# The attention branch's bias times gate moved from VectorE to GpSimd

**Profile.** The page is one execution under the profiler, slowest core; times in us unless marked ns, Lnnn a source line. Parts: engine busy times, 40 slices in busy tenths (PEclk is TensorE's granted clock), DMA queues, the critical chain, the costliest instruction groups (busy, mean ns, idle before and its releaser), DMA issues.

```text
span 2042.8 us, 27068 instructions
## 1 busy us (share of the span) xinstructions
PE 1893.8 (93%) x9078; PEld 910.9 (45%) x9078; DVE 1573.8 (77%) x2467; ACT 1116.5 (55%) x1754; POOL 428.6 (21%) x439
## 2 busy tenths in 40 slices
PE   6551689999999999999999999999999999999998
PEld 4531334444444444444444444444444444444444
DVE  6859888796969697887969696978879696969632
ACT  5565474637455564747374655646373745556332
POOL 3322302121112222121212122221212111222211
PEclk9665789999999999999999999999999999999999
DMA  6421022332323232423323232323233232323232
GB/s 209 159 67 31 31 63 63 76 73 78 72 82 72 72 82 55 99 62 84 70 72 72 83 71 72 82 59 95 62 74 70 82 72 82 72 72 63 62 73 52
DMA packets 74232, 155.31 MB, mean 76 GB/s; under 512 B 8785, under 2 KB 16977, under 8 KB 74194
## 3 DMA queue, kind: packets, MB, share of 16 engines
q0 software_dynamic: 26448, 82.32, 21.1%
q1 hardware_dynamic: 47746, 72.51, 10.3%
HBM read 54.67 MB, written 33.55 MB: 43 GB/s over the span
## 4 chain that ended last, share of the span: by engine, by line
PE 80%; ACT 5%; DVE 3%; issue 2%; POOL 0%; ACTq 0%; DVEq 0%; POOLq 0%
PE Y L478 21%; PE PG L468 20%; PE PU L468 20%; PE PX L331 9%; PE PX L408 8%; ACT ev L613 3%; ACT ra L655 1%; PE PX L382 1%; PE PX L495 1%; ACT rb L657 1%; DVE rfg L1110 0%; ACT sqr L731 0%; DVE q_sum L901 0%; DVE lnt L993 0%; ACT hr L728 0%
## 5 line engine op out<-in xcount | busy, mean ns | idle before, releaser
L468 PE MATMUL PG<-h,wgu 128*128 128x512 f16 x2048 | 491.4, 380 | 0.4 <-ACT hid L721 0.4
L468 PE MATMUL PU<-h,wgu 128*128 128x512 f16 x2048 | 485.5, 380 | 3.0 <-DVE wgu L974 2.6
L478 PE MATMUL Y<-wpr,hr 128*128 128x512 bf16 x2048 | 487.7, 381 | 0.0
L728 ACT ACTIVATE hr<-hb 128x512 f16<-128x512 f32 x256 | 160.5, 627 | 360.8 <-DVE hb L1164 360.4
L721 ACT ACTIVATE hid<-PG 128x512 f32<-128x512 f32 x256 | 151.7, 593 | 361.7 <-PE PG L468 361.5
L468 PEld LDWEIGHTS PG<-h,wgu 128*128 128x128 bf16 x2048 | 197.0, 98 | 250.4 <-DVE h L1023 23.6
L468 PEld LDWEIGHTS PU<-h,wgu 128*128 128x128 bf16 x2048 | 200.6, 98 | 239.6 <-DVE wgu L974 3.1
L478 PEld LDWEIGHTS Y<-wpr,hr 128*128 128x128 f16 x2048 | 200.2, 99 | 238.6 <-DVE ev L1187 7.4
L1164 DVE TENSOR_TENSOR hb<-PU,hid 128x512 f32<-128x512 f32 x256 | 175.6, 686 | 144.3 <-PE PU L468 141.7
L1323 POOL TENSOR_TENSOR tick<-tick 128x1 f32<-128x1 f32 x127 | 66.2, 521 | 906.5 <-ACT sqr L731 802.0
L1169 DVE TENSOR_TENSOR hr<-hb,hr 128x512 f16<-128x512 f32 x256 | 175.1, 684 | 47.1 <-ACT hr L728 47.1
(11 more groups left out here) (190 smaller groups left out, 2437.7 us busy)
## 6 DMA issues: line engine op xcount, KB each, us to landing
hid<-sqr POOLq DMA_DIRECT2D x127, 512.0 KB, 4.5
z<-in_L_attn_x_dram SPq DMA_DIRECT2D x32, 512.0 KB, 4.0
x1n<-in_L_attn_x_dram SPq DMA_DIRECT2D x32, 512.0 KB, 4.0
out_dram<-x1n SPq DMA_DIRECT2D x32, 512.0 KB, 2.8
sqr<-in_L_ffn_w_gate_up_dram SPq DMA_DIRECT2D x32, 256.0 KB, 3.7
out_dram<-yb POOLq DMA_DIRECT2D x15, 512.0 KB, 5.7
out_dram<-ev POOLq DMA_DIRECT2D x15, 512.0 KB, 7.4
sqr<-in_L_ffn_w_proj_dram SPq DMA_DIRECT2D x16, 256.0 KB, 3.4
```

Source lines behind the costliest of these rows:

```text
L468: last = mm(bank[:, :], wgu[:, k, up * H + hm * P:up * H + (hm + 1) * P], h2[:, p, k, :], start=k == p == 0, stop=k == KD - 1 and p == 1)
L478: last = mm(Y[j][:, :], hr[:, hm % 4, p, j * P:(j + 1) * P], wpr[:, hm, :], start=hm == p == 0, stop=hm == HM - 1 and p == 1)
L728: A(hr[:, hm % 4, 0, :], hb[:, hm % 2, :], ACT.Copy).then_inc(sg["hid_hi"], 1)
```

**Starting point.**

| what | value |
|---|---|
| time, median of 3 runs | 2040.01 us (2039.6 to 2041.24) |
| profiled execution: its time, its span | 2044.53 us, 2042.8 us |
| TensorE matmuls busy | 1893.8 us (93%) |
| VectorE busy | 1573.8 us (77%) |
| ScalarE busy | 1116.5 us (55%) |
| GpSimd busy | 428.6 us (21%) |
| one iteration, 1000.2 to 1112.4 us: TensorE, VectorE, GpSimd busy | 111.81, 90.01, 22.49 us of 112.20 |
| chain that ended last: TensorE, ScalarE, VectorE | 80%, 5%, 3% |

**Task.**

```
h = layernorm(x) * (1 + ca) + sa
x = x + ga * (scan(h) @ W_out + b_out)        # the change acts here
h = layernorm(x) * (1 + cb) + sb
x = x + gb * (rms_norm(silu(h @ Wg) * (h @ Wu)) @ Wp)
```

**Modification.** GpSimd forms `gated_bias` = bias times gate once, in step 1 of the iteration before the first chunk's hidden layer. In step 4 of each iteration that carries a chunk `a`, it adds `gated_bias` to the four tiles of `x1n`. In step 12 VectorE does one operation a tile, the product times the scale times the gate; GpSimd's residual addition then waits for that operation itself.

```
+        gated_bias = sb("gated_bias", [P, B, D], f32)
...
-                    V.scalar_tensor_tensor(yb[:, j % 2, :], PX[j % 2][:, :], UNSCALE, bout_row[:, :], ALU.mult, ALU.add)\
+                    V.scalar_tensor_tensor(yb[:, j % 2, :], PX[j % 2][:, :], UNSCALE, ga_row[:, j // JB, :], ALU.mult, ALU.mult)\
                      .then_inc(sg["wout_free"], 1)
-                    dve.wait_ge(sg["wout_free"], NT * a + j + 1)
-                    V.tensor_tensor(yb[:, j % 2, :], yb[:, j % 2, :], ga_row[:, j // JB, :], ALU.mult)\
-                     .then_inc(sg["y_ready"], 1)
...
-                def residual(j):
+                def add_bias(j):
                     if j == 0:
                         pool.wait_ge(sg["x_again"], 16 * B * (a + 1))
-                    pool.wait_ge(sg["y_ready"], NT * a + j + 1)
+                    G.tensor_tensor(x1n[:, j, :], x1n[:, j, :], gated_bias[:, j // JB, :], ALU.add)\
+                     .then_inc(sg["biased"], 1)
+
+                def residual(j):
+                    pool.wait_ge(sg["biased"], NT * a + j + 1)
+                    pool.wait_ge(sg["wout_free"], NT * a + j + 1)
                     G.tensor_tensor(x1n[:, j, :], x1n[:, j, :], yb[:, j % 2, :], ALU.add).then_inc(sg["x1_ready"], 1)
...
+                    if i_is(i, -1) and hm == 1:
+                        pool.wait_ge(sg["row_made"], 1)
+                        for bb in range(B):
+                            last = G.tensor_tensor(gated_bias[:, bb, :], bout_row[:, :], ga_row[:, bb, :], ALU.mult)
+                        last.then_inc(sg["bias_gated"], 1)
+                        pool.wait_ge(sg["bias_gated"], 1)
+                    if a2 and hm == 4:
+                        for j in range(NT):
+                            add_bias(j)
```

More of the change, by code:

```diff
@@ L153, in adaln_block @@
             "raw_in0", "raw_in1", "raw_in2", "raw_in3",
-            "bound_step", "peaks_wide", "peaks_all", "gain_made", "last_sum", "last_sum_v", "last_out", "zeroed", "ident_zeroed", "ident_made", "sil_made", "sil_spread", "mod_done", "mod_read", "wsplit_hi", "wsplit_lo",
+            "bound_step", "peaks_wide", "peaks_all", "gain_made", "biased", "bias_gated", "last_sum", "last_sum_v", "last_out", "zeroed", "ident_zeroed", "ident_made", "sil_made", "sil_spread", "mod_done", "mod_read", "wsplit_hi", "wsplit_lo",
             "exp_made", "sp_step", "sp_made", "brow_done", "brow_kept", "row_made", "raw_cast", "raw_sign", "raw_abs",
```

**After the run.** Slower: a run takes 3.1% more time than it did.

The changed kernel takes 2105.53 us (median of 4 runs, 2100.61 to 2109.68) against 2040.62 us: a ratio of 1.0312, 95% interval 1.0300 to 1.0324, so 65 us slower. The profiled execution took 2100.61 us with a span of 2098.9 us, 56.1 us more than the span of before.

What follows compares the result with a forecast made beforehand. The prediction took TensorE to bound the steady state. Stalls of 38 to 47 us over 15 iterations, plus 0 to 5 us of setup against less than 1 us saved, led from about 2039 us to 2080 us, range 2050 to 2092.

Steps and rivals of the forecast that it cites:

- The operation saved gives nothing back: Step 12: removing VectorE's second multiply, 2.8 us an iteration, gains nothing, since VectorE idles 2.51 us there waiting for ScalarE.
- GpSimd's additions and VectorE's operations exclude each other: Step 4: they exclude each other when VectorE reads both operands from SBUF; a 0.69 us multiply had taken 1.27 us.
- Additions push in one by one between VectorE's operations: Step 4: four GpSimd additions of 1.26 us push in between VectorE's back-to-back operations, delaying `hb` by up to 5.0 us.
- its fuller case: Step 4: all four additions come ahead of the product `hb`, delaying it 5.0 us and stalling TensorE 3.1 us an iteration.
- Slack of 1.9 us, wait of 3.1 us (or 2.5, if one addition came behind the product): Up matmuls after `hb`: delay beyond 1.9 us of slack stalls TensorE 3.1 or 2.5 us, 38 to 47 us over 15 iterations.
- 0 to 5 us for the setup: Setup, where VectorE sets the pace: four additions and two products cost 0 to 5 us, against less than 1 us saved.
- counted only what makes TensorE wait: Steady state: TensorE is busy over 99% of a 112.2 us iteration, so only what makes it wait counts.
- The other side: Step 4: additions enter only where VectorE pauses, 1.9 us of slack hides them, time about 2039 us; within 0.2% had chance 0.10.

**Why the prediction was right in direction and short in size.**

The change made the kernel 65 us slower, 2105.53 us against 2040.62. The main cause: four GpSimd additions in step 4 of each iteration hold VectorE for some 4.6 us. VectorE then makes the product `hb`, without which TensorE cannot start its next up matmuls, and the slack of that product covers less than half of the delay. Without these additions the kernel took 2042.93 us against 2042.42 of before, and with them alone, the attention branch otherwise as before, 2101.63 us. In the profiled execution TensorE's waits came to 40.3 us, and matmuls that ran at a lower clock behind them to another 14.3 us.

- **The operation saved gives nothing back: right.** It lies in step 12, where VectorE then waits for ScalarE. With the saving alone the idle time there grew from 2.51 to 3.24 us, and the time stayed (ratio 1.0004, 0.9994 to 1.0013).
- **GpSimd's additions and VectorE's operations exclude each other: right.** The forecast took this from a multiply that had stretched from 0.69 to 1.27 us under a GpSimd addition. After the change one VectorE operation stretched from 1.21 to 5.80 us. The Trainium skill, on the page "SBUF — State Buffer", section "SBUF: two separate sides", says that a VectorE operation with two SBUF inputs and a GpSimd operation that reads SBUF contend for a port pair under an exclusive lock, held for one whole instruction. The trace agrees with the exclusion. But the VectorE operation did not come in between two additions: it waited through all four.
- **Additions push in one by one between VectorE's operations: not so, without much harm to the sum.** They ran as one block of 5.20 us. All four came ahead of the product that TensorE waits for, which the forecast had as its fuller case, with a hold of 5.0 us; VectorE was held for 4.6.
- **Slack of 1.9 us, wait of 3.1 us (or 2.5, if one addition came behind the product): right in size.** The 15 waits came to 40.3 us, 2.7 us each, inside the forecast of 38 to 47 us, though below the 3.1 us of the case that came true. With additions for two tiles alone the hold was 2.15 us, TensorE waited for 3.6 us in all and the loss was 8.9 us instead of half of 65: only what exceeds the slack is paid.
- **0 to 5 us for the setup, the work ahead of the first chunk, with four additions and two products: inside in size, its cause not shown.** The first gate matmul started 2.3 us later after the change, but 2.6 us later with the additions left out as well, and in two kernels with the same setup its start differed by 4.2 us.
- **The step that failed: the forecast counted only what makes TensorE wait, and put nothing down for the matmuls behind the wait.** After nine of the 15 waits TensorE's granted clock fell (0.55 over one such stretch, the lower level, 1.2 GHz, being 0.5), and the 16 matmuls behind the wait took 1.3 to 1.7 us longer: 14.3 us in the profiled execution. With the waits filled by 180 unneeded matmuls the clock stayed up and the kernel took 2090.01 us, against 2102.37 us for the change unaltered on the same chip. That filled time lies inside the forecast range of 2050 to 2092 us; the clock is the term that the sum lacked. The trace of before could have told of it: there 16 matmuls behind a wait of 1.16 us took 1.7 us longer, at a granted clock of 0.53.
- **The other side, additions let in only where VectorE pauses,** did not happen: they ran back to back, and VectorE waited.

The Trainium skill, on the page "TensorE: Matmul & The Clock Gate", Part 1, says that an idle array falls from 2.4 to 1.2 GHz, and that the gate's own timing does not start with the kernel's work. The trace agrees with the first: slow matmuls stand behind idle time. The second is shown by no run here; that a wait of 2.57 us was followed by slow matmuls and one of 2.56 us was not would fit it.

What stays open: the medians differ by 64.9 us and the profiled executions by 56.1. The changed kernel's median lies 4.9 us above its profiled execution (2105.53 against 2100.61 us), and that of before 3.9 us below its own (2040.62 against 2044.53 us). The slowest run of the changed kernel had a mean granted clock of 0.948 and the profiled one 0.953, which would fit more waits with a fall of the clock; the next slowest, 2108.32 us, had 0.952, which would not explain it. These runs have no trace here.

**What to carry to other kernels.**

An engine that is idle on the whole is not free: before moving work to GpSimd, look at what VectorE does in that very step, whether it reads two operands from SBUF there, and how long TensorE can do without its next result. Count the operations that are moved as one block, and compare the block with the slack. And where a wait is put into a dense run of matmuls, price it twice: the wait (2.7 us on average here), and the matmuls behind it at the lower clock (1.3 to 1.7 us after nine of 15 waits). Look in the trace of before for a wait that shows the second price.

**What the runs showed of the hardware.**

- Four independent GpSimd additions kept VectorE out for the whole block: one operation of 1.21 us took 5.80 us, and 5.83 us with the other form of the branch; under two additions 3.36 us. Each addition is recorded with 1.54 us (median) and the four together with 5.20, so their records overlap; whether that is why VectorE does not come in between them is not shown.
- The fall of the clock is not settled by the wait's length alone: in the changed kernel's trace a wait of 2.56 us was followed by matmuls at full speed (1.90 us for eight), and one of 2.57 us by matmuls at a lower clock (3.34 us). In the trace of before the clock fell behind a wait of 1.16 us (3.38 us for eight).
- Unneeded work made the kernel faster: 180 matmuls in the place of idle time, 12.4 us less.
